# Reordering the first stretch of a 16-head attention kernel, and running its maximum pass 44 items ahead

## The chip, the cores and the metric

One core of one Trainium2 chip. The metric is the device time of the kernel in microseconds (us); the time before is 909.8 us, the median of 3 runs (908.03 to 909.81).

## What is computed

A sequence of 2048 rows of 128 features goes through one pre-norm transformer layer in float32: causal attention with 16 heads of 64, then a linear layer on 8-bit rounded activations.

```python
x = x + attention(layernorm(x), Wq, Wk, Wv, Wo, bo)   # x: (1, 2048, 128); logits / 8, causal, softmax
x = x + ffn(layernorm(x), ternary_weight, bias, act_scale)
# ffn: x_int = clip(round(x / scale), -127, 127); (x_int * scale) @ (ternary_weight - 1).T + bias
```

## The kernel before, in words

Five engines run five programs written out by hand: TensorE (PE) multiplies, VectorE (DVE) reduces, subtracts and adds, ScalarE (ACT) exponentiates and copies out of PSUM, GpSimd (POOL) masks and adds, SyncE (SP) issues every DMA. They meet only through semaphores, and each works strictly in its own order.

Heads come in 8 pairs (A and B). The 2048 queries are four blocks of 512. Three kinds of work run through each pair:

- **Items** (`item`, `ITEM`): the maximum pass. One item is a product of 128 queries with up to 512 keys (L640) and VectorE's maximum over it (L915 for a full chunk, L920 and L921 for a chunk that holds the diagonal). There are 80 per pair: 8, 16, 24 and 32 for blocks 0 to 3. At the last item of a block VectorE makes `row_max`. Items alternate between two banks (`max_0`, `max_1`), so an item on TensorE waits until VectorE has taken the one two before; the earliest ones (`EARLY_ITEMS`, `item_bank`) use four banks, two of which belong to the scores.
- **Units** (`scores`, `exp`, `values`): one unit is 128 keys against a block of queries; 40 per pair, 4, 8, 12 and 16 by block. TensorE makes the scores of both heads (L656, L659), ScalarE the exponentials (L801), GpSimd masks diagonal units (L1181) and adds the sums of the exponentials (L1202, L1206), in blocks 2 and 3 together with VectorE (`add_up_shared`: L942, L946), and TensorE multiplies with the values two units later (L677).
- **Events**: projections `k`, `q`, `v` of the next pair (L551 to L553, L564 to L566; ScalarE's copies L752, L753, VectorE's or GpSimd's remainders L867, L1224), `shift` (the row maxima turned, L585, negated, L765, and sent to `qy` by DMA, L488 and L491), `sum` (L589, then VectorE's chain L890, L894, L898, L906) and `out` (L614).

`all_steps` walks pairs and steps; `at_step` turns step s into a pair and its unit u. `items_at` gives step u the items 2u + `AHEAD` and the next; numbers over 80 are items of the next pair. `FIRST_EVENTS` (first pair) and `EVENTS` (others) say which event follows which unit. Everything up to step 8 of the first pair stands in the list `BEFORE`, which each engine walks with its own meaning of each entry: `ln`, `stats`, `roots`, `norm` are the parts of the first layer norm, `turn` c transposes 512 rows of it and splits them in a high and a low part (L693, L828, L1071), `tw` prepares the second layer's weights, `end` is the remainder of a projection. Before step 8 the list covers items 0 to 53, units 0 to 7. In the last pair, layer norm, rounding and the second layer of finished blocks are woven in (`LAST_EVENTS`, `LAST_ROOTS`, `LAST_WORK`, `LAST_HELP`); the root there needs another table of ScalarE than the exponential. The weights' high and low parts are made by `split_weights` (L377, L379), for the first pair by GpSimd behind `constant_rows(0)`.

## Time and profile before

| | |
|---|---|
| median of 3 runs | 909.8 us |
| the profiled execution | 909.66 us |
| its span, first to last instruction | 907.9 us |
| mean granted TensorE clock | 0.985 |

All readings are of the one profiled execution. Times of instructions are counted from the span's start. In the views by stretch, the length comes first, then each engine's busy time with its instructions, the granted clock as a share of full speed, the DMA engines' share and GB/s. A busy TensorE is not TensorE at its peak: the ends of its matmuls are modelled, and a matmul is drawn over the start of the next. "Idle before" names what ended the idle time.

### The profile page before, as it was taken

To read this page: it belongs to the slowest core of one execution; us is meant where nothing else is said; L and a number is where in the kernel's file an instruction comes from. 1 tells how busy PE (TensorE), PEld (TensorE's weight loads), DVE (VectorE), ACT (ScalarE), POOL (GpSimd) and SP (SyncE) were. 2 spreads that over 40 slices of the span, in tenths; PEclk is the share of its full clock that TensorE was granted. 3 is DMA by queue.
4 is the path that set the end of the run, shared out by engine and by line. 5 is a ranking of instruction groups with operands and counts; after the bars stand their busy time and mean duration, and the time that the engine had idled before them with its cause. 6 is when DMAs were issued, how large, how long until landed. Compare 5 with 4: busy or idle time off the path is not lost.

```text
span 907.9 us, 12855 instructions
## 1 busy us (share of the span) xinstructions
PE 847.5 (93%) x3929; PEld 501.7 (55%) x3929; DVE 742.6 (82%) x1752; ACT 418.6 (46%) x620; POOL 493.2 (54%) x476
## 2 busy tenths in 40 slices
PE   4798999999999999999999999999999999999884
PEld 2555555556555555656566555556565555655443
DVE  7667989787877888888878888889887889868875
ACT  3544444445445434445444454445444444434561
POOL 6655446644466446654467346654367444575460
PEclk9899999999999999999999999999999999999896
DMA  3111110101101120101101120111101011100000
GB/s 94 26 36 34 29 61 21 33 12 24 24 13 50 25 69 2 44 12 24 25 13 49 24 71 2 27 30 24 24 13 27 13 49 45 24 13 0 1 24 23
DMA packets 20228, 26.25 MB, mean 29 GB/s; under 512 B 3264, under 2 KB 11456, under 8 KB 19648
## 3 DMA queue, kind: packets, MB, share of 16 engines
q1 hardware_dynamic: 20160, 25.44, 10.9%
q8 instruction: 31, 0.51, 0.2%
q14 instruction: 37, 0.30, 0.1%
HBM read 3.28 MB, written 1.05 MB: 5 GB/s over the span
## 4 chain that ended last, share of the span: by engine, by line
PE 63%; DVE 21%; issue 8%; ACT 4%; POOL 2%; DMA 1%; DVEq 0%; SPq 0%; ACTq 0%; POOLq 0%
PE o_ps L677 18%; PE max L640 12%; PE st L656 10%; PE st L659 10%; DVE part_max L915 5%; PE misc L614 2%; ACT probs L801 2%; DVE misc L898 2%; DVE junk L921 2%; DVE part_max L920 2%; PE misc L589 2%; POOL acc L1206 2%; DVE acc L942 2%; DVE recip L890 1%; PE misc L564 1%
## 5 line engine op out<-in xcount | busy, mean ns | idle before, releaser
L1206 POOL TENSOR_TENSOR acc<-acc,probs 128x512 f32<-128x512 f32 (+5 forms) x256 | 335.5, 1310 | 217.2 <-ACT probs L801 202.7
L801 ACT ACTIVATE probs<-st 128x1024 f32<-128x1024 f32 (+1 forms) x320 | 281.0, 895 | 361.7 <-PE st L659 356.3
L915 DVE TENSOR_REDUCE part_max<-max 128x1 f32<-128x512 f32 x383 | 253.9, 680 | 45.8 <-PE max L640 43.4
L677 PE MATMUL o_ps<-probs,v 128*64 128x512 f32 (+3 forms) x1280 | 272.0, 544 | 2.5 <-POOL probs L1181 2.4
L946 DVE TENSOR_TENSOR acc<-acc,probs 128x512 f32<-128x512 f32 (+1 forms) x192 | 152.8, 796 | 7.4 <-POOL probs L1181 3.8
L677 PEld LDWEIGHTS o_ps<-probs,v 128*64 128x64 f32 x1280 | 77.2, 136 | 128.0 <-issue 86.6
L1202 POOL TENSOR_TENSOR acc<-probs 128x512 f32<-128x512 f32 (+2 forms) x32 | 54.0, 1689 | 102.5 <-ACT probs L801 102.5
L1181 POOL TENSOR_SCALAR_AFFINE_SELECT probs<-probs 128x256 f32<-128x256 f32 x128 | 58.9, 460 | 56.8 <-ACT probs L801 56.6
L920 DVE TENSOR_REDUCE part_max<-max 128x1 f32<-128x384 f32 (+1 forms) x187 | 76.8, 411 | 6.6 <-PE max L640 6.5
L921 DVE CUSTOM_DVE_ANT_0 junk<-max,mask_qk 128x128 f32<-128x128 f32 x251 | 70.7, 282 | 7.9 <-PE max L640 6.8
L656 PE MATMUL st<-qx_1a,kx_1a 128*128 128x512 f32 (+2 forms) x160 | 61.0, 381 | 2.4 <-DMA qy_1b<-shift 2.1
L656 PE MATMUL st<-qx_0a,kx_0a 128*128 128x512 f32 (+2 forms) x160 | 59.4, 371 | 2.2 <-issue 2.2
L640 PE MATMUL max<-kx_0b,qx_0b 128*128 128x512 f32 (+2 forms) x158 | 55.1, 418 | 5.4 <-DVE part_max L915 4.3
L640 PE MATMUL max<-kx_1b,qx_1b 128*128 128x512 f32 (+2 forms) x160 | 54.4, 413 | 5.1 <-DVE part_max L915 3.8
L656 PE MATMUL st<-qx_1b,kx_1b 128*128 128x512 f32 (+2 forms) x160 | 58.7, 367 | 0.0
L656 PE MATMUL st<-qx_0b,kx_0b 128*128 128x512 f32 (+2 forms) x160 | 58.2, 364 | 0.0
L640 PE MATMUL max<-kx_1a,qx_1a 128*128 128x512 f32 (+2 forms) x160 | 54.4, 409 | 2.4 <-DVE part_max L921 1.1
L640 PE MATMUL max<-kx_0a,qx_0a 128*128 128x512 f32 (+2 forms) x156 | 50.9, 402 | 4.8 <-DVE part_max L915 3.3
L640 PEld LDWEIGHTS max<-kx_1b,qx_1b 128*128 128x128 f32 x160 | 28.3, 188 | 33.3 <-DVE part_max L915 12.4
L640 PEld LDWEIGHTS max<-kx_0b,qx_0b 128*128 128x128 f32 x158 | 28.1, 190 | 33.6 <-DVE part_max L921 11.8
L640 PEld LDWEIGHTS max<-kx_1a,qx_1a 128*128 128x128 f32 x160 | 27.9, 188 | 30.9 <-DVE part_max L921 12.1
L640 PEld LDWEIGHTS max<-kx_0a,qx_0a 128*128 128x128 f32 x156 | 27.3, 192 | 23.3 <-DVE part_max L921 7.3
(192 smaller groups left out, 1342.2 us busy)
## 6 DMA issues: line engine op xcount, KB each, us to landing
v<-xn SPq DMA_DIRECT2D x4, 1024.0 KB, 5.2
kx_0a<-kx_0a SPq DMA_DIRECT2D x16, 128.0 KB, 2.3
kx_0b<-kx_0b SPq DMA_DIRECT2D x16, 128.0 KB, 2.3
kx_1a<-kx_1a SPq DMA_DIRECT2D x16, 128.0 KB, 2.2
kx_1b<-kx_1b SPq DMA_DIRECT2D x16, 128.0 KB, 2.3
x_sb<-in_L_attn_x SPq DMA_DIRECT2D x4, 256.0 KB, 3.6
qy_0a<-qx_0a SPq DMA_DIRECT2D x8, 128.0 KB
qy_0b<-qx_0b SPq DMA_DIRECT2D x8, 128.0 KB
```

The costliest lines, as they stand in the source:

```text
L640: pe.matmul(to[:, 0:w], qx[pair.parity][h][:, BLOCK * b + P * r:BLOCK * b + P * (r + 1)], kx[pair.parity][h][:, BLOCK * ch:BLOCK * ch + w] ...
L656: pe.matmul(to[:, c0:BLOCK], kx[pair.parity][h][:, keys], qx[pair.parity][h][:, BLOCK * b + c0:BLOCK * (b + 1)], start=True, stop=False, s ...
L659: mm = pe.matmul(to[:, c0:BLOCK], ky[pair.parity][h][:, keys], qy[b % 2][h][:, c0:BLOCK], start=False, stop=True, skip_group_check=True)
L677: mm = pe.matmul(o_ps[HEAD * h:HEAD * (h + 1), c0:BLOCK], v_sb[pair.parity][:, j, HEAD * h:HEAD * (h + 1)], probs[u % RING][:, h, c0:BLOCK ...
L801: act.activation(probs[u % RING][:, :, c0:BLOCK], st_ps[u % 2][:, :, c0:BLOCK], ACT.Exp, scale=SCALE).then_inc(probs_done, 1)
L915: dve.tensor_reduce(part_max[:, b, row, ch:ch + 1], logits[:, :], AX.X, ALU.max).then_inc(max_taken, 1)
L920: dve.tensor_reduce(part_max[:, b, row, b:b + 1], logits[:, 0:P * r], AX.X, ALU.max)
L921: dve.tensor_tensor_reduce(out=junk[row % 2][:, :], in0=logits[:, P * r:P * (r + 1)], in1=mask_qk[:, :], scale=1.0, scalar=LOWEST, op0=ALU ...
L946: dve.tensor_tensor(to[:, c0:BLOCK], to[:, c0:BLOCK], probs[u % RING][:, B, c0:BLOCK], ALU.add).then_inc(acc_shared, 1)
L1181: pool.affine_select(out=tile, in_=tile, compare_op=ALU.is_ge, fill=0.0, base=0, pattern=[[0, 2], [1, P]], channel_multiplier=-1).then_inc ...
L1202: pool.tensor_tensor(to[:, :, c0:BLOCK], probs[(u - 1) % RING][:, heads, c0:BLOCK], probs[u % RING][:, heads, c0:BLOCK], ALU.add).then_inc ...
L1206: pool.tensor_tensor(to[:, :, c0:BLOCK], to[:, :, c0:BLOCK], probs[u % RING][:, heads, c0:BLOCK], ALU.add).then_inc(acc_pool, 1)
```

## The change

Seven edits, all in the order or the place of work; nothing is computed differently.

1. `AHEAD` 38 becomes 44, and `BEFORE` covers items 0 to 59 instead of 0 to 53 before step 8.
2. The weights of the first pair are split by VectorE, right behind `ln`; GpSimd waits for that before its memsets `constant_rows(0)`.
3. The statistics of rows 512 to 2047 are cut in two: block 1 before `turn` 0, blocks 2 and 3 behind it. `end k` 0 comes before `norm` 1, `v` 0 and `v` 1 come before `k` 1.
4. A dummy exponential ("warm") stands behind items 0 to 3 on ScalarE.
5. Only items 0 to 7 use four banks (before: 0 to 13), and unit 0 stands behind item 11 instead of item 13.
6. The rest of `BEFORE` puts one projection, unit or value product between two items; `sum` 0 stands behind item 53, unit 7 behind item 55, `end sum` behind unit 7, then items 56 to 59.
7. In both tables `shift` of block 3 moves from step 21 to 19 and `shift` of the next pair's block 1 from 34 to 32; in `EVENTS` `q` 2 goes from 19 to 21 and `v` 5 from 32 to 33; in `FIRST_EVENTS` `k` and `q` of the next pair move.

```diff
-AHEAD = 38
+AHEAD = 44
...
 FIRST_EVENTS = {
-    6: ("sum", 0, 0), 8: ("shift", 0, 2), 9: ("k", 1, 0), 10: ("v", 1, 0), 11: ("q", 1, 0), 12: ("out", 0, 0),
-    13: ("k", 1, 1), 14: ("sum", 0, 1), 16: ("v", 1, 1), 17: ("q", 1, 1), 18: ("out", 0, 1), 19: ("k", 1, 2), 20: ("v", 1, 2),
-    21: ("shift", 0, 3), 22: ("v", 1, 3), 24: ("v", 1, 4), 25: ("q", 1, 2), 26: ("sum", 0, 2), 28: ("v", 1, 5),
-    29: ("k", 1, 3), 30: ("out", 0, 2), 31: ("shift", 1, 0), 33: ("q", 1, 3), 34: ("shift", 1, 1),
+    1: ("v", 0, 6), 2: ("sum", -1, 3), 4: ("out", -1, 3), 5: ("v", 0, 7), 6: ("sum", 0, 0), 8: ("shift", 0, 2),
+    9: ("k", 1, 0), 10: ("v", 1, 0), 11: ("q", 1, 0), 12: ("out", 0, 0), 13: ("k", 1, 1), 14: ("sum", 0, 1),
+    16: ("v", 1, 1), 17: ("q", 1, 1), 18: ("out", 0, 1), 19: ("shift", 0, 3), 20: ("v", 1, 2), 21: ("k", 1, 2),
+    22: ("v", 1, 3), 23: ("k", 1, 3), 24: ("v", 1, 4), 25: ("q", 1, 2), 26: ("sum", 0, 2), 28: ("v", 1, 5),
+    29: ("q", 1, 3), 30: ("out", 0, 2), 31: ("shift", 1, 0), 32: ("shift", 1, 1),
 }
...
 EVENTS = {
...
-    16: ("v", 1, 0), 17: ("k", 1, 2), 18: ("out", 0, 1), 19: ("q", 1, 2), 20: ("v", 1, 1), 21: ("shift", 0, 3),
+    16: ("v", 1, 0), 17: ("k", 1, 2), 18: ("out", 0, 1), 19: ("shift", 0, 3), 20: ("v", 1, 1), 21: ("q", 1, 2),
     22: ("v", 1, 2), 24: ("v", 1, 3), 25: ("k", 1, 3), 26: ("sum", 0, 2), 28: ("v", 1, 4),
-    29: ("q", 1, 3), 30: ("out", 0, 2), 31: ("shift", 1, 0), 32: ("v", 1, 5), 34: ("shift", 1, 1),
+    29: ("q", 1, 3), 30: ("out", 0, 2), 31: ("shift", 1, 0), 32: ("shift", 1, 1), 33: ("v", 1, 5),
 }
...
 BEFORE = [
-    ("ln", 0), ("stats", 1), ("turn", 0), ("roots", 1), ("k", 0), ("q", 0), ("norm", 1), ("end", "k", 0),
-    ("turn", 1), ("v", 0), ("end", "q", 0), ("k", 1), ("tw", 0), ("items", 0, 4), ("q", 1), ("items", 4, 8),
-    ("end", "k", 1), ("turn", 2), ("v", 1), ("shift", 0), ("end", "q", 1), ("turn", 3), ("k", 2), ("items", 8, 10),
-    ("q", 2), ("items", 10, 12), ("end", "k", 2), ("items", 12, 14), ("unit", 0), ("end", "q", 2),
-    ("items", 14, 16), ("v", 2), ("items", 16, 18), ("unit", 1), ("values", 0), ("items", 18, 20), ("v", 3),
-    ("items", 20, 22), ("unit", 2), ("values", 1), ("items", 22, 24), ("k", 3), ("items", 24, 26), ("shift", 1),
-    ("unit", 3), ("values", 2), ("end", "k", 3), ("items", 26, 28), ("q", 3), ("items", 28, 30), ("end", "q", 3),
-    ("items", 30, 32), ("values", 3), ("items", 32, 34), ("v", 4), ("items", 34, 36), ("unit", 4),
-    ("items", 36, 38), ("v", 5), ("items", 38, 40), ("unit", 5), ("values", 4), ("items", 40, 42), ("v", 6),
-    ("items", 42, 44), ("v", 7), ("items", 44, 46), ("unit", 6), ("values", 5), ("items", 46, 48), ("sum", 0),
-    ("items", 48, 50), ("unit", 7), ("items", 50, 52), ("end", "sum", 0), ("items", 52, 54),
+    ("ln", 0), ("split", 0), ("stats", 1), ("turn", 0), ("stats", 2), ("k", 0), ("roots", 1), ("q", 0), ("v", 0),
+    ("end", "k", 0), ("norm", 1), ("end", "q", 0), ("turn", 1), ("v", 1), ("k", 1), ("tw", 0), ("items", 0, 4),
+    ("warm", 0), ("q", 1), ("items", 4, 8), ("end", "k", 1), ("turn", 2), ("shift", 0), ("end", "q", 1),
+    ("turn", 3), ("k", 2), ("items", 8, 10), ("q", 2), ("items", 10, 12), ("end", "k", 2), ("unit", 0),
+    ("items", 12, 14), ("v", 2), ("end", "q", 2), ("items", 14, 16), ("unit", 1), ("items", 16, 18), ("values", 0),
+    ("items", 18, 20), ("v", 3), ("items", 20, 22), ("unit", 2), ("items", 22, 24), ("values", 1),
+    ("items", 24, 26), ("shift", 1), ("unit", 3), ("items", 26, 28), ("k", 3), ("items", 28, 30), ("values", 2),
+    ("end", "k", 3), ("items", 30, 32), ("q", 3), ("items", 32, 34), ("values", 3), ("end", "q", 3),
+    ("items", 34, 36), ("unit", 4), ("items", 36, 38), ("v", 4), ("items", 38, 40), ("unit", 5),
+    ("items", 40, 42), ("values", 4), ("items", 42, 44), ("v", 5), ("items", 44, 46), ("unit", 6),
+    ("items", 46, 48), ("values", 5), ("items", 48, 50), ("v", 6), ("items", 50, 52), ("v", 7), ("items", 52, 54),
+    ("sum", 0), ("items", 54, 56), ("unit", 7), ("end", "sum", 0), ("items", 56, 60),
 ]
...
-EARLY_ITEMS = [k for e in BEFORE[:BEFORE.index(("unit", 0))] if e[0] == "items" for k in range(e[1], e[2])]
+EARLY_ITEMS = list(range(8))
...
+                elif e[0] == "warm":
+                    act.activation(warm[:, :], eps[:, :], ACT.Exp)
...
+                elif e[0] == "split":
+                    split_weights(dve, Pair(0))
                 elif e[0] == "stats":
-                    for c in range(1, BLOCKS):
+                    for c in range(e[1], e[1] + 1 if e[1] == 1 else BLOCKS):
...
+            pool.wait_ge(w_done, 1)
             constant_rows(0)
             pool.wait_ge(consts, 3)
-            split_weights(pool, Pair(0))
-            pool.wait_ge(w_done, 1)
```

## Rows read from the trace of the kernel before

**Rows 1.** The page: span, and busy time of each engine (share of the span).

```profile
span 907.9 us, 12855 instructions
PE 847.5 (93%) x3929; PEld 501.7 (55%) x3929; DVE 742.6 (82%) x1752; ACT 418.6 (46%) x620; POOL 493.2 (54%) x476
```

**Rows 2.** Busy time by stretch: PE, PEld, DVE, ACT, POOL; last, VectorE's `part_max` alone.

```profile
40.00:60.00 20.00, 17.78 (x85) 10.74 (x83) 13.97 (x41) 9.65 (x20) 13.22 (x12) 1.00 0.18 41
...
94.40:198.40 104.00, 100.57 (x457) 58.08 (x455) 88.90 (x205) 47.60 (x67) 58.27 (x56) 1.00 0.13 33
198.40:303.70 105.30, 104.14 (x502) 63.07 (x502) 87.10 (x203) 51.50 (x81) 57.19 (x56) 1.00 0.10 24
...
38.00:69.10 31.10, 18.99 (x46) 1.00 0.12 27
```

**Rows 3.** Timeline of the first 20 us: start, duration (of all merged), instruction, idle before.

```profile
5.29 1.80 POOL L1152 MEMSET ky_0b<- 64x2048 f32 x1
...
7.85 1.26 POOL L379 TENSOR_TENSOR w_split<-w_raw,w_split 128x512 fp32r<-128x512 f32 x1
...
6.25 2.95 DVE L366 TENSOR_SCALAR xn<-x_sb,mean_var,inv 128x128 f32<-128x128 f32 x4
9.11 2.67 DVE L964 BATCH_NORM_STATS2 stats<-x_sb 128x6 f32<-128x128 f32 x12
11.82 0.69 DVE L1071 TENSOR_TENSOR xT_lo<-st,xT_hi 128x512 fp32r<-128x512 f32 x1
...
14.63 1.11 DVE L366 TENSOR_SCALAR xn<-x_sb,mean_var,inv 128x128 f32<-128x128 f32 x4
...
17.57 0.69 DVE L1071 TENSOR_TENSOR xT_lo<-st,xT_hi 128x512 fp32r<-128x512 f32 x1 [0.53 <-ACT xT_hi L828]
...
12.57 0.79 PE L551 MATMUL max<-xT_hi,w_split 128*128 128x512 f32 x1 [2.14 <-DVE xT_lo L1071]
```

**Rows 4.** Timeline around unit 0.

```profile
33.00 0.08 DVE L921 DVE_READ_ACCUMULATOR2_ANT part_max<- 128x1 f32 x1
...
33.19 0.47 PE L656 MATMUL st<-qx_0a,kx_0a 128*128 128x512 f32 x1 [1.91 <-issue]
...
38.05 1.08 PE L677 MATMUL o_ps<-probs,v 128*64 128x512 f32 x4
...
32.18 1.28 ACT L801 ACT_TABLE_LOAD   x1
34.57 1.02 ACT L801 ACTIVATE probs<-st 128x1024 f32<-128x1024 f32 x1 [1.11 <-PE st L659]
```

**Rows 5.** Busy time and clock of three short stretches, columns as in rows 2.

```profile
34.00:37.00 3.00, 3.00 (x12) 2.62 (x11) 1.36 (x4) 1.32 (x3) 1.19 (x2) 0.50 0.00 0
...
72.00:76.00 4.00, 3.90 (x19) 2.08 (x19) 2.54 (x9) 0.33 (x2) 2.79 (x3) 1.00 0.00 0
...
840.00:843.00 3.00, 3.00 (x12) 1.49 (x11) 1.97 (x7) 1.33 (x3) 1.39 (x3) 0.50 0.02 5
```

**Rows 6.** Timeline: two later waits of TensorE before step 8.

```profile
45.76 0.27 PE L585 MATMUL misc<-ident,row_max 128*8 128x128 f32 x1 [0.78 <-ACT yT L835]
...
71.69 0.98 PE L640 MATMUL max<-kx_0a,qx_0a 128*128 128x512 f32 x2 [1.48 <-DVE part_max L915]
```

**Rows 7.** Timeline of the last pair, where block 3 of the units begins.

```profile
835.38 1.28 ACT L774 ACT_TABLE_LOAD   x1
...
837.15 1.28 ACT L801 ACT_TABLE_LOAD   x1
...
839.58 0.77 PE L656 MATMUL st<-qx_1a,kx_1a 128*128 128x512 f32 x1 [2.15 <-DMA qy_1b<-shift]
```

**Rows 8.** Timeline near 94 us: one shared addition on both engines.

```profile
94.11 2.95 POOL L1206 TENSOR_TENSOR acc<-acc,probs 128x512 f32<-128x512 f32 x2 [2.85 <-ACT probs L801]
...
94.26 1.68 DVE L946 TENSOR_TENSOR acc<-acc,probs 128x512 f32<-128x512 f32 x1
97.47 0.68 DVE L946 TENSOR_TENSOR acc<-acc,probs 128x512 f32<-128x512 f32 x1
```

## The prediction, as put on record

> **What bounds the kernel now.** I read the page first: TensorE is busy for 847.5 us of 907.9, VectorE for 742.6 [rows 1]. Then the busy time by stretch. A pair that projects values for two pairs takes 105.3 us with TensorE busy for 104.14; one that does not takes 104.0 us with 100.57 busy [rows 2]. So seven eighths of the kernel are bound by TensorE's work, which the change leaves as it is, and what idles there is 1.2 us in one kind of pair and 3.4 us in the other. Before step 8 it is otherwise: from 40 to 60 us TensorE is busy for 17.78 of 20 us while VectorE has 13.97 [rows 2]; each waits for the other in turn. So I went through the timeline up to 75 us and from 820 us on, looking for waits of TensorE and for what they wait for. The reader should look at the bracket at the end of a TensorE row, and at the granted clock behind it.
>
> The execution that was traced took 909.66 us, its span is 907.9, so 1.8 us lie around the span; the median of the runs, 909.8, is 0.1 above it. I take gains from 909.66.
>
> **Start (edits 2 and 3).** The four normalising steps of block 0 take 2.95 us [rows 3], the same four 1.11 us for block 1 [rows 3]. The first lie beside GpSimd's memset (to 7.09 us), its cast and its subtraction (7.85 to 9.11) [rows 3], all three gone from there when GpSimd waits for the split. So they end at about 7.4 us instead of 9.2. VectorE now pays for the split: the cast is bounded by one normalising step of 128 columns (0.28) and by four (1.11), I take 0.5, nearer to the subtraction of the same width; the subtraction of 512 columns is 0.69 as in xT_lo. Then 4 of the 12 statistics (2.67/12 = 0.22 each, 0.9), then xT_lo at 9.4 instead of 11.82. The projection of k 0 starts at 10.2 instead of 12.57 [rows 3]: 2.4 us earlier. Where does that lead go? VectorE next has 8 statistics (1.8) and 12 aggregations (0.9), to 12.8; then the two remainders of k 0 (1.4), which stood behind the normalising of block 1 and now stand ahead of it, to 14.2; then the inverses (four small instructions between the roots and 14.63, 0.9) and four steps (1.11), to 16.2, where before it was 15.74. From there TensorE's turn (1.1), ScalarE's copy (0.6) and xT_lo of block 1, at 18.1 instead of 17.57 [rows 3]. The remainders of q 0 are then done already, which took 1.4 us behind xT_lo before. The first items come at 19.8 instead of 19.95. Of 2.4 us, **0.1** is left; bounds 0 and 2.4. GpSimd's memsets (4.6 us), moved to 8.6, end at 13.3 and are needed at unit 0, 30 us in; its normalising of blocks 2 and 3 starts 0.5 us later, and still ends before block 3 is turned, which comes behind items 0 to 7. SP's queue gets nothing new here. From the first item to 28.6 us VectorE is busy without a gap and keeps its order, so nothing is gained. The dummy exponential costs ScalarE a table load of 1.28 us (and 0.2 for itself) at about 20.9 us; behind it queue the copies of q 1, whose remainder VectorE reaches at 26.5: hidden, by some 3 us.
>
> **Unit 0 (edits 4 and 5).** TensorE idles for 1.91 us before unit 0 [rows 4]. It waits until VectorE has taken item 13 (the last of it at 33.08 us), since items 0 to 13 use the scores' banks. With 8 early items it can go at once behind item 11, at about 31.2. The first exponential started at 34.57 behind its scores; its table load had ended at 33.46. With the load gone it can start at about 32.2, when ScalarE has its copies of q 2 done. The granted clock is 0.50 from 34 to 37 us [rows 5], the lower level, 1.2 GHz, right behind that wait, so more is at stake than the wait. I follow both engines to the first product with values, in both kernels behind item 17: VectorE, which before had nothing to take from 33.1 us until unit 0 and the next items were through TensorE, takes items 12 to 17 (0.3 to 0.75 each, 3.5 us) from 32.5 on and is at item 17 at about 35.4; TensorE's own work up to there, at the full clock, is shorter. So the product starts at 35.4 instead of 38.05 [rows 4]: **2.6**. Bounds: 1.9, the wait alone, and 3.9, with the whole of the slow stretch (3.6 us at half speed, 1.8, and some 0.2 more).
>
> **The rest of the first stretch (edit 6).** At 45.76 TensorE waits for 0.78 us, for ScalarE's copies of k 3, before the turn of the row maxima [rows 6]; unit 3 now stands there and k 3 behind it: **0.8**, bounds 0 and 1.6, as some six short waits of 0.3 may go or come. At 71.69 it waits for 1.48 us [rows 6], since VectorE has items and the four steps of the sums (2.4 us) at once. The new order keeps the four steps behind unit 7, then has four items with nothing of TensorE's between them. With two banks TensorE does items 56 and 57, waits for the four steps, then follows VectorE item by item. I take **-0.5**; bounds +1.5 (the wait gone) and -1.5 (a second one as long).
>
> **44 ahead (edits 1 and 7).** Six items move from the last pair to the first stretch. Each is about 0.25 us of TensorE (a quarter of the 1.08 of four products as wide [rows 4]) and 0.55 of VectorE (18.99 us of maxima for the 34 items that TensorE starts from 38 to 69.1 us [rows 2]). On TensorE that is 1.4 to 1.5 us more before step 8 and 1.4 less in steps 18 to 20 of the last pair, where TensorE has no gap: **0**; bounds +1.4 (absorbed in the waits before step 8) and -1.4. In the pairs between, each step has the same number of items, scores, products and sums; only kinds change: the eight cheap diagonal items of block 0 move from steps 21 to 24 to steps 18 to 21, under the remainders of k at step 18, and q moves from step 19 to 21. I take 0.1 us per pair, **0.7**; bounds: the gaps' sum of some 16 us is out of reach as most of it hangs on the sums' steps, so +4, and -7 by the rival below. SP sends the row maxima two steps earlier; no one waits there but in the last pair.
>
> **Last pair.** At 839.58 TensorE has waited 2.15 us for the DMA of the row maxima of block 3 [rows 7]. With `shift` at step 19 they are there. But what is late next? ScalarE loads the root's table (835.38), takes roots, loads the exponential's (837.15, to 838.43) and only then does unit 22's exponential (0.43), on which the scores of unit 24 wait as well. Without the shift's own 0.25 us in that chain, they go at 838.8 instead of 839.58: **0.75**; bounds 0.25 and 2.15. Behind the wait the clock is 0.50 from 840 to 843 [rows 5]. A wait of 1.48 us near 71 was followed by 1.00 from 72 to 76 [rows 5, 6]; the wait that is left is 1.4 us. So I expect the full clock, and unit 24's scores in 0.95 us instead of 1.9, less what ScalarE hides: **0.8**; bounds 0 and 1.7.
>
> **Sum.** 0.1 + 2.6 + 0.8 - 0.5 + 0 + 0.7 + 0.75 + 0.8 = 5.25 us. 909.66 - 5.25 = **904.4 us**.
>
> **A rule against the change.** At 94.26 VectorE's shared addition takes 1.68 us, where the next takes 0.68; GpSimd's addition had begun 0.15 us before it [rows 8]. Other items ahead of an addition change which of the two begins first, and one that begins second costs 1.0 us more; the sum above counts none, the first rival counts one per pair.
>
> The Trainium skill ("SBUF — State Buffer", section "Who interferes with whom") says that a VectorE instruction with two SBUF inputs and a GpSimd instruction that reads SBUF exclude each other until the first has ended. By that rule, the trace agrees.
>
> **Rivals.**
> - *Slower, by blocked additions.* VectorE reaches its addition just behind GpSimd's in one more place per pair, where TensorE then waits for items. Price 1.68 - 0.68 = 1.0 us [rows 8], over 7 pairs 7 us: 909.66 - 5.25 + 7 = 911.4. It decides from 1.0 us per pair on (5.25 + 1.8 over 7). For it: VectorE has 88.9 us of 104 in such a pair [rows 2]. Against it: where VectorE is late already, its addition starts later and ends with the same release. Chance 0.08.
> - *Given back before step 8.* The list's new part has six more items, and each runs at VectorE's pace; the gain at unit 0 shrinks to the wait alone (1.9), the sums cost 1.5, and the clock behind 839 us falls as before. 0.1 + 1.9 + 0.4 - 1.5 + 0.7 + 0.5 = 2.1 us: 907.5. For it: VectorE ends the old list in arrears [rows 6]. Chance 0.17.
> - *The lead carries.* The 2.4 us at k 0 survive through block 1, because its normalising is not behind the remainders of k 0 in fact, or these are hidden; and the pairs gain 0.4 us each. 5.25 + 2.3 + 2.1 = 9.65: 900.0. For it: everything up to the first item is one chain on VectorE. Chance 0.17.
> - *Forecast*, 904.4, its own range 902 to 906.8: 0.54. Outside all four: 0.04.
>
> The range reaches to the second and third cases: 900.0 to 908.0 (0.1 left out on each side). About 0.2%, 1.8 us, is what a measurement can tell from no change; 909.8 less that is 908.0. Faster 0.85, same 0.07, slower 0.08: the slower case and part of the fourth for slower, the edge of the second for same.
>
> **What would show it.** In the profile after: k 0's first matmul near 10.2 us and the first item near 19.8; unit 0's scores near 31.3 with no wait, and the first product with values near 35.4; granted clock 1.00 from 34 to 37; no DMA named in the wait near 835, but ScalarE's exponential; the distance from one pair's 94 us place to the next within 0.3 us of 104.0 and 105.3. If that distance grows by 1 us, the slower case holds. If the first item comes at 17.5, the third does.

## The result, and the profile after

The changed kernel took 901.23 us (median of 4 runs, 900.01 to 901.69) where the kernel before took 908.91 beside it: a ratio of 0.9914, 95% interval 0.9896 to 0.9931, so 7.7 us less by the medians where 5.25 were forecast. The execution that was traced took 900.78 us against 909.66, which is 8.9 us less. The page of the kernel after, its first lines:

```profile
span 899.1 us, 12859 instructions
PE 846.0 (94%) x3929; PEld 500.0 (56%) x3929; DVE 750.2 (83%) x1754; ACT 419.1 (47%) x621; POOL 497.7 (55%) x474
```

TensorE's busy time is 1.5 us under that of [rows 1], and VectorE's is 7.6 us above it, for 1.1 us of splitting and little else that is new. So VectorE spent more time in its instructions, and the kernel was still faster. That was the first sign that what counts may be not how long VectorE is held up but where.

The timeline of the kernel after (start, duration of all merged, instruction, idle before), at the places that answer to [rows 3, 4, 6, 7]:

```profile
6.17 1.11 DVE L368 TENSOR_SCALAR xn<-x_sb,mean_var,inv 128x128 f32<-128x128 f32 x4
7.20 0.42 DVE L379 CAST w_split<-w_raw 128x512 fp32r<-128x512 f32 x1
7.65 0.69 DVE L381 TENSOR_TENSOR w_split<-w_raw,w_split 128x512 fp32r<-128x512 f32 x1
9.25 0.69 DVE L1077 TENSOR_TENSOR xT_lo<-st,xT_hi 128x512 fp32r<-128x512 f32 x1
...
10.00 0.80 PE L553 MATMUL max<-xT_hi,w_split 128*128 128x512 f32 x1 [1.48 <-DVE xT_lo L1077]
...
19.56 0.78 PE L642 MATMUL max<-kx_0a,qx_0a 128*128 128x256 f32 x2
...
30.02 0.39 PE L658 MATMUL st<-qx_0a,kx_0a 128*128 128x512 f32 x1
...
31.18 1.03 ACT L803 ACTIVATE probs<-st 128x1024 f32<-128x1024 f32 x1
...
34.73 1.08 PE L679 MATMUL o_ps<-probs,v 128*64 128x512 f32 x4
...
65.34 1.02 ACT L803 ACTIVATE probs<-st 128x1024 f32<-128x1024 f32 x1 [2.69 <-PE st L661]
...
68.52 1.04 PE L642 MATMUL max<-kx_0a,qx_0a 128*128 128x512 f32 x2 [2.51 <-DVE part_max L919]
...
71.18 1.02 ACT L803 ACTIVATE probs<-st 128x1024 f32<-128x1024 f32 x1 [4.81 <-PE st L661]
...
301.31 3.25 POOL L1211 TENSOR_TENSOR acc<-acc,probs 128x512 f32<-128x512 f32 x2 [2.91 <-ACT probs L803]
301.34 0.66 DVE L950 TENSOR_TENSOR acc<-acc,probs 128x512 f32<-128x512 f32 x1
...
823.16 0.27 PE L587 MATMUL misc<-ident,row_max 128*8 128x128 f32 x1 [0.78 <-DVE x_sb L1000]
...
831.63 0.47 PE L658 MATMUL st<-qx_1a,kx_1a 128*128 128x512 f32 x1 [1.61 <-ACT probs L803]
```

The first product with values comes 3.3 us earlier than in [rows 4], at 34.73. Unit 7's exponential starts at 65.34, unit 8's only at 71.18, and between them stands a wait of 2.51 us that takes the place of the 1.48 of [rows 6]. At 301.3, VectorE's addition and GpSimd's start 0.03 us apart and VectorE's takes 0.66 us.

The next view is the busy time by stretch of the kernel after, columns as in [rows 2]:

```profile
34.00:37.00 3.00, 2.89 (x15) 1.47 (x13) 1.91 (x8) 0.81 (x1) 2.77 (x5) 1.00 0.00 0
70.00:72.00 2.00, 2.00 (x7) 1.07 (x7) 0.81 (x6) 0.82 (x1) 0.00 (x0) 0.50 0.00 0
...
831.00:834.00 3.00, 2.31 (x13) 1.27 (x14) 1.79 (x7) 1.81 (x4) 2.19 (x4) 1.00 0.00 0
```

The granted clock is full where [rows 5] had 0.50 twice, and it is 0.50 (1.2 GHz) right behind the new wait.

**Where the time went.** The start of each unit's exponential is the mark by which two kernels are compared, because all of them do the same 320. In the kernel before these starts are 34.57 (unit 0), 70.24 (unit 8), 93.94 (unit 16 of the first pair) and 819.62 (unit 16 of the last), and the span ends at 907.9. The table gives each run's difference to that, in us. The column for unit 16 of the last pair, less the one for unit 16 of the first, is what the seven pairs between give.

| kernel | unit 0 | unit 8 | unit 16 | unit 16, last pair | end |
|---|---|---|---|---|---|
| after | -3.38 | +0.94 | -0.55 | -6.90 | -8.88 |
| x3: new first stretch, 38 ahead | -2.41 | -3.47 | -5.04 | -5.10 | -6.26 |
| x2: 44 ahead alone | -0.14 | +6.25 | +5.24 | -3.31 | -5.96 |
| x1, z2: after, old event tables (twice) | -1.89, -2.89 | +1.46, +1.46 | -0.87, -0.06 | -9.46, -8.64 | -11.11, -11.20 |
| x4: split on GpSimd | -0.11 | +4.32 | +2.11 | -4.38 | -6.36 |
| y4: unit 0 behind item 13 | +0.58 | +3.42 | +1.03 | -5.60 | -7.40 |
| y1: memset at the wrong addition | -0.19 | -0.35 | -0.30 | +0.14 | -0.79 |
| z1: memset at the right addition | -0.16 | -0.94 | +0.72 | -5.02 | -6.15 |
| y2: after, memset on VectorE | -2.07 | +2.53 | +0.29 | -2.65 | -3.34 |
| y3, z3: x1 with earlier sums (twice) | -1.41, -2.13 | +2.81, +0.84 | +0.45, -1.54 | -8.11, -10.29 | -8.72, -10.85 |
| z4: x3 with two more items ahead | -2.77 | -3.79 | -5.39 | -16.08 | -17.78 |

Each row is one execution, and the rows of kernels traced twice say how far one can be trusted. Those of x1 and z2 lie 1.0 us apart at unit 0 and 0.8 at unit 16, those of y3 and z3 2.0 us apart at units 8 and 16 and 2.1 at the end. What the seven pairs give repeats far better: 8.59 and 8.59 for x1 and z2, 8.56 and 8.75 for y3 and z3.

### The profile page after: what moved, and what is told of

It is laid out like the page before. It is cut to its first block, busy times and chain, and to the rows that moved or that the text cites. A ratio compares the mean times of both kernels' runs of the same rounds, so it can differ in the third digit from the quotient of the medians.

```text
span 899.1 us, 12859 instructions
## 1 busy us (share of the span) xinstructions
PE 846.0 (94%) x3929; PEld 500.0 (56%) x3929; DVE 750.2 (83%) x1754; ACT 419.1 (47%) x621; POOL 497.7 (55%) x474
## 4 chain that ended last, share of the span: by engine, by line
PE 69%; DVE 17%; issue 6%; ACT 4%; POOL 3%; DMA 0%; DVEq 0%; ACTq 0%; POOLq 0%
PE o_ps L679 20%; PE max L642 14%; PE st L661 11%; PE st L658 11%; DVE part_max L919 4%; PE misc L616 3%; POOL acc L1211 2%; PE misc L591 2%; ACT probs L803 2%; DVE acc L946 1%; PE misc L566 1%; PE misc L553 1%; DVE acc L950 1%; DVE recip L894 1%; PE misc L554 1%
## 5 line engine op out<-in xcount | busy, mean ns | idle before, releaser
L950 DVE TENSOR_TENSOR acc<-acc,probs 128x512 f32<-128x512 f32 (+1 forms) x192 | 160.8, 837 | 8.0 <-POOL probs L1186 3.9
L1186 POOL TENSOR_SCALAR_AFFINE_SELECT probs<-probs 128x256 f32<-128x256 f32 x128 | 61.4, 480 | 54.5 <-ACT probs L803 53.9
L924 DVE TENSOR_REDUCE part_max<-max 128x1 f32<-128x256 f32 (+1 forms) x188 | 76.6, 407 | 9.2 <-PE max L642 8.5
L642 PE MATMUL max<-kx_0a,qx_0a 128*128 128x512 f32 (+2 forms) x158 | 54.1, 418 | 3.7 <-DVE part_max L919 2.5
L642 PE MATMUL max<-kx_0b,qx_0b 128*128 128x512 f32 (+2 forms) x158 | 53.3, 403 | 1.0 <-DVE part_max L919 0.6
L642 PEld LDWEIGHTS max<-kx_0a,qx_0a 128*128 128x128 f32 x158 | 27.8, 192 | 26.0 <-DVE part_max L919 12.4
```

The source lines that it names most:

```text
L642: pe.matmul(to[:, 0:w], qx[pair.parity][h][:, BLOCK * b + P * r:BLOCK * b + P * (r + 1)], kx[pair.parity][h][:, BLOCK * ch:BLOCK * ch + w] ...
L924: dve.tensor_reduce(part_max[:, b, row, b:b + 1], logits[:, 0:P * r], AX.X, ALU.max)
L950: dve.tensor_tensor(to[:, c0:BLOCK], to[:, c0:BLOCK], probs[u % RING][:, B, c0:BLOCK], ALU.add).then_inc(acc_shared, 1)
L1186: pool.affine_select(out=tile, in_=tile, compare_op=ALU.is_ge, fill=0.0, base=0, pattern=[[0, 2], [1, P]], channel_multiplier=-1).then_inc ...
```

## The experiments

**x1, x2, x3: the parts of the change.** x1 is the kernel after with both event tables as before (edit 7 undone).

```diff
-    16: ("v", 1, 0), 17: ("k", 1, 2), 18: ("out", 0, 1), 19: ("shift", 0, 3), 20: ("v", 1, 1), 21: ("q", 1, 2),
+    16: ("v", 1, 0), 17: ("k", 1, 2), 18: ("out", 0, 1), 19: ("q", 1, 2), 20: ("v", 1, 1), 21: ("shift", 0, 3),
```

> The changed kernel with both event tables as before (edit 7 undone): shift of block 3 at step 21, q 2 of the next pair at 19. The two traces show that each pair from the second to the seventh ends 0.7 to 1.2 us earlier after the change, 5.9 us in all, nearly all of it between units 16 and 24, where I had put 0.1 per pair. Theory A (cheap diagonal items under the k and q remainders, by 44 ahead alone): the pairs keep their gain and only the last pair loses, as its wait for the row maxima's DMA comes back: 902 to 903 us. Theory B (q moved away from the remainder of k at step 18): the pairs' gain goes with the tables, 906 to 908 us.

Measured: 900.38 us, ratio 0.9901 (0.9884 to 0.9919), below both forecasts. That the pairs keep their gain, as theory A has it, held; that the last pair loses did not. Edit 7 gains nothing; the pairs give 8.6 us without it and 6.35 with it.

x2 is the kernel before with six more items at the end of its list.

```diff
-AHEAD = 38
+AHEAD = 44
...
-    ("items", 48, 50), ("unit", 7), ("items", 50, 52), ("end", "sum", 0), ("items", 52, 54),
+    ("items", 48, 50), ("unit", 7), ("items", 50, 52), ("end", "sum", 0), ("items", 52, 60),
```

> The kernel before with AHEAD 44 and nothing else but six more items at the end of the list before step 8. Theory A: the pairs gain 5 to 6 us here too, the last pair 1.4 (no items in steps 18 to 20), and the six items cost 2 to 4 us before step 8 (1.4 of TensorE and VectorE's pace): 903.5 to 906 us against 908.9. Theory B: the pairs gain nothing, 908 to 911 us.

Measured: 904.87 us, ratio 0.9956 (0.9942 to 0.997), within theory A's range. It is 6.25 us late at unit 8, and the seven pairs give back 8.55.

x3 is the new first stretch without the six items, and the old tables.

```diff
-AHEAD = 44
+AHEAD = 38
...
-    ("sum", 0), ("items", 54, 56), ("unit", 7), ("end", "sum", 0), ("items", 56, 60),
+    ("sum", 0), ("unit", 7), ("end", "sum", 0),
```

> The new first stretch alone: AHEAD 38, old tables, items 0 to 53 in the new order. If the first stretch is worth what the exponentials show at unit 6 (5.9 us) and the sums' steps take back as before (the wait of 1.5 us stays), it is 904 to 906 us. If most of it goes back before step 8 even without the six items, as VectorE sets the pace there, 907 to 908.5.

Measured: 904.05 us, ratio 0.9945 (0.993 to 0.996). It leads by 5.04 us at unit 16 and by 5.10 seven pairs later. So a lead won at the start is kept whole and gives nothing more, and all that the pairs gain belongs to `AHEAD`.

**x4 and y4: two parts of the start.** x4 is the kernel after with the split on GpSimd.

```diff
-    ("ln", 0), ("split", 0), ("stats", 1), ("turn", 0),
+    ("ln", 0), ("stats", 1), ("turn", 0),
...
-            pool.wait_ge(w_done, 1)
             constant_rows(0)
             pool.wait_ge(consts, 3)
+            split_weights(pool, Pair(0))
+            pool.wait_ge(w_done, 1)
```

> The changed kernel with the split of the first pair's weights on GpSimd again (edit 2 undone), and the memsets ahead of it. k 0 then starts near 12.3 instead of 10.0 us. By my step (of 2.4 us only 0.1 to 0.2 reach the first item) the time stays within 1 us of the changed kernel, 901 to 902. If the lead does carry, it is 2 us slower, 903.

Measured: 902.29 us, ratio 0.9929 (0.9908 to 0.9951). Timeline of x4, the split and TensorE behind it:

```profile
7.87 1.26 POOL L381 TENSOR_TENSOR w_split<-w_raw,w_split 128x512 fp32r<-128x512 f32 x1
...
11.92 0.80 PE L553 MATMUL max<-xT_hi,w_split 128*128 128x512 f32 x1 [1.48 <-DVE xT_lo L1077]
...
21.56 0.78 PE L642 MATMUL max<-kx_0a,qx_0a 128*128 128x256 f32 x2
```

With the split on GpSimd the first item comes at 21.56, 2.0 us behind the kernel after and 1.6 behind the kernel before. So the new order of edit 3 costs some 1.6 us by itself, and edit 2 gives some 2.0 in that order; other traces of either list put the first item up to 0.5 us elsewhere. By the end of the kernel nothing of it is shown: the medians are 1.1 us apart and the two intervals overlap.

y4 is the kernel after with unit 0 behind item 13 and 14 early items again.

```diff
-    ("turn", 3), ("k", 2), ("items", 8, 10), ("q", 2), ("items", 10, 12), ("end", "k", 2), ("unit", 0),
-    ("items", 12, 14), ("v", 2), ("end", "q", 2), ("items", 14, 16), ("unit", 1), ("items", 16, 18), ("values", 0),
+    ("turn", 3), ("k", 2), ("items", 8, 10), ("q", 2), ("items", 10, 12), ("end", "k", 2), ("items", 12, 14),
+    ("unit", 0), ("v", 2), ("end", "q", 2), ("items", 14, 16), ("unit", 1), ("items", 16, 18), ("values", 0),
...
-EARLY_ITEMS = list(range(8))
+EARLY_ITEMS = list(range(14))
```

> The changed kernel with unit 0 behind item 13 again and items 0 to 13 on four banks (edit 5 undone; the dummy exponential stays). By my step the wait before unit 0 (1.9 us) and the slow stretch behind it come back, 2 to 3.5 us at the exponential of unit 1, and what is left at the end is at most that: 903 to 904.5 us. If VectorE's pace before step 8 hides it, the exponential of unit 8 stands where it does in the changed kernel, within 1 us, and the time too: 901 to 902 us.

Measured: 902.76 us, ratio 0.9935 (0.9913 to 0.9956). Its trace is 2.5 us behind that of the kernel after at unit 8 and 1.5 behind at the end. The intervals of the two overlap, and the median lies between the two forecasts, so what edit 5 is worth at the end, if anything, is not shown.

**y1, z1, y2: who begins first.** Why do the pairs gain? The timeline of the kernel before at the place in the third pair that answers to [rows 8]:

```profile
303.45 2.95 POOL L1206 TENSOR_TENSOR acc<-acc,probs 128x512 f32<-128x512 f32 x2 [2.85 <-ACT probs L801]
303.60 1.68 DVE L946 TENSOR_TENSOR acc<-acc,probs 128x512 f32<-128x512 f32 x1
...
306.53 0.90 PE L640 MATMUL max<-kx_0b,qx_0b 128*128 128x512 f32 x2 [1.08 <-DVE part_max L915]
```

GpSimd begins 0.15 us first, VectorE's addition takes 1.68 us instead of 0.68, the maxima behind it come late, and TensorE waits 1.08 us. In the kernel after other items stand ahead of VectorE's addition, and both additions begin at 301.3. If that is the cause, a short instruction put ahead of one of the two must turn the gain on or off. y1 tried it in the kernel before, with a memset (added work, nothing else changed).

```diff
+        nap = sb("nap", [P, 2 * P])
...
+                    if j == 2 and b in SHARED:
+                        pool.memset(nap[:, :], 0.0)
                     pool.tensor_tensor(to[:, :, c0:BLOCK], to[:, :, c0:BLOCK], probs[u % RING][:, heads, c0:BLOCK],
```

> The kernel before, with one thing more: GpSimd clears a scratch tile of 128x256 (about 0.3 us) ahead of its third shared addition of blocks 2 and 3 (unit 14 and unit 26 of each pair), nothing is taken away. In the trace of before, VectorE's addition there begins 0.15 us behind GpSimd's and takes 1.68 us; after the change it begins level with it and takes 0.66, and TensorE's wait of 1.1 us behind it shrinks to 0.3. Theory: 44 ahead gains 0.65 us per pair only because VectorE comes first there. Then this kernel is faster than before though it does more: 16 blocked additions become unblocked, each worth up to 1.1 us where TensorE waits behind it (once or twice per pair): 6 to 12 us, 897 to 903 us. Rival (the kinds of items set VectorE's load, the block is a side effect): no change, 909 us.

Measured: 908.94 us, ratio 1.0 (0.999 to 1.0011), against the expectation. The timeline of y1 tells why:

```profile
299.17 0.31 POOL L1208 MEMSET nap<- 128x256 f32 x1 [0.81 <-ACT probs L802]
299.44 1.27 POOL L1209 TENSOR_TENSOR acc<-acc,probs 128x512 f32<-128x512 f32 x1
299.85 1.41 DVE L943 TENSOR_TENSOR acc<-probs 128x512 f32<-128x512 f32 x1
...
303.31 2.94 POOL L1209 TENSOR_TENSOR acc<-acc,probs 128x512 f32<-128x512 f32 x2 [2.60 <-ACT probs L802]
303.71 1.42 DVE L947 TENSOR_TENSOR acc<-acc,probs 128x512 f32<-128x512 f32 x1
```

GpSimd runs one unit ahead of VectorE. The memset delayed GpSimd's addition at 299.44; the one that blocks VectorE at 303.71 belongs to the next unit and was left as it was. The run left the place in question blocked and says nothing on the theory. It shows how long a block lasts, though: GpSimd's addition ends at 300.71 and VectorE's, begun meanwhile, at 301.26. The pair behind it ends at 304.58 (the first of GpSimd's two takes 1.27 us) and 305.13. In the kernel before it is 304.72 and 305.27, so VectorE's ends 0.55 us behind GpSimd's each time, however late it began. z1 puts the same memset ahead of the next unit's addition, once per pair:

```diff
+                    if j == 3 and b == 2:
+                        pool.memset(nap[:, :], 0.0)
```

> The kernel before (AHEAD 38, its own lists), with a GpSimd memset of 128x256 (0.31 us in the run y1) ahead of one addition only, that of the unit with j 3 of query block 2 (unit 15). In the kernel before GpSimd starts this addition at 303.45 and VectorE its own of unit 14 at 303.60, which then takes 1.68 us instead of 0.68, and TensorE waits 1.08 us for VectorE's part_max at 306.5. With the memset GpSimd's addition would start near 303.72, after VectorE's. Theory A (the pairs' gain of AHEAD 44 is that this addition of VectorE is no longer behind GpSimd's): VectorE's addition near 303.6 takes 0.66 to 0.7 us, GpSimd's behind it up to 0.7 more, TensorE's wait at 306.5 falls under 0.5, and the kernel gains 0.3 to 0.6 us per pair, 2 to 4.5 us in all: 905 to 907 against a before of 909. Theory B (the gain comes from the longer lead as such, whoever starts first): no gain, 908.8 to 909.8. A partial outcome would be a gain in every other pair only (about 1.0 us per two pairs, 906).

Measured: 903.57 us (5 runs), ratio 0.993 (0.9918 to 0.9943). Timeline of z1, same place:

```profile
302.65 0.31 POOL L1208 MEMSET nap<- 128x256 f32 x1 [2.83 <-ACT probs L802]
302.81 0.66 DVE L947 TENSOR_TENSOR acc<-acc,probs 128x512 f32<-128x512 f32 x1
302.92 3.12 POOL L1209 TENSOR_TENSOR acc<-acc,probs 128x512 f32<-128x512 f32 x2
...
304.72 0.91 PE L641 MATMUL max<-kx_0b,qx_0b 128*128 128x512 f32 x2
```

VectorE begins first by 0.11 us, takes 0.66, and TensorE's wait behind it is gone. Seven pairs give 5.74 us from one added memset of 0.31 us per pair, where the six more items gave 8.6 with the old tables and 6.35 with the new. All of it comes at this place, which VectorE reaches as the exponential of unit 16 starts: between units 16 and 20 z1 gains 0.84 us per pair on average, and every four units behind that agree with the kernel before within 0.01 us. By the medians z1 is 6.1 us faster than the kernel before, more than the 2 to 4.5 expected.

The blocked time itself did not go away, it moved on by one unit. Means over pairs 2 to 7 of VectorE's additions of units 14 and 15: 1.69 and 0.68 us in the kernel before, 0.66 and 1.60 in z1, 0.66 and 1.39 in the kernel after.

y2 does the reverse: it delays VectorE in the kernel after (added work again).

```diff
+                    if j == 2 and b in SHARED:
+                        dve.memset(nap[:, :], 0.0)
```

> The reverse on the changed kernel: VectorE clears 128x64 (0.1 us) ahead of the same additions. Theory: it now comes second at unit 14, the addition takes 1.6 us again and TensorE's wait is back: 0.6 to 0.7 us per pair, 5 us in all, 906 us, from 1.6 us of added work. Rival: only the added 16 x 0.1 us of VectorE, at most 1.6, so 901 to 903 us.

Measured: 904.68 us, ratio 0.9951 (0.9933 to 0.9969), 3.5 us slower than the kernel after for sixteen memsets of 0.11 us, 1.8 us in all. That is between the two forecasts, so up to half of the loss may be the added work. Timeline of y2:

```profile
303.13 2.95 POOL L1214 TENSOR_TENSOR acc<-acc,probs 128x512 f32<-128x512 f32 x2 [2.90 <-ACT probs L804]
303.26 0.11 DVE L952 MEMSET nap<- 128x64 f32 x1
303.31 1.65 DVE L953 TENSOR_TENSOR acc<-acc,probs 128x512 f32<-128x512 f32 x1
...
306.21 1.09 PE L643 MATMUL max<-kx_0b,qx_0b 128*128 128x512 f32 x2 [0.96 <-DVE part_max L920]
```

The blocked addition and the wait of about 1 us are back (units 14 and 15 take 1.66 and 0.68 us on average), and the pairs give 2.94 us instead of 6.35.

The waits of TensorE (engine, line, waited for; us in total, times, longest) from 198 to 785 us tell how much of this a wait shows. In the kernel before:

```profile
PE max L640 <- DVE part_max L915: 6.7, 8, 1.1
PE misc L564 <- DVE o_norm L906: 2.5, 6, 0.5
PE max L640 <- DVE part_max L921: 1.3, 6, 0.3
```

In the kernel after:

```profile
PE max L642 <- DVE part_max L919: 4.6, 8, 1.1
PE misc L616 <- DVE ky_1b L871: 1.9, 3, 0.6
PE misc L566 <- DVE o_norm L910: 1.3, 3, 0.4
```

That is 10.5 us before, 7.8 after (5.9 in z1, 9.9 in y2, 7.4 in z4). In z1 the fall of 4.6 us is nearly all of the 4.8 that its exponentials gain over that stretch. In the kernel after the fall of 2.7 is half of 5.4, and in z4 3.1 is a third of 8.55. Pauses too short for this view hold a part of the rest. From unit 16 of the second pair to unit 0 of the last, TensorE is idle for 12.4 us of 583.1 before, 8.2 of 577.7 after and 7.2 of 574.5 in z4. What then remains, 1.2 us after and 3.4 in z4, is time in which TensorE is drawn as busy (570.7 before, 569.5, 567.3), with the granted clock 1.00 in all three; it was not taken apart.

**y3, z3: earlier sums.** x1 with `sum` 0 ahead of items 44 and 45 and units 6 and 7 spread behind it, to shorten the wait of 2.51 us.

```diff
-    ("items", 46, 48), ("values", 5), ("items", 48, 50), ("v", 6), ("items", 50, 52), ("v", 7), ("items", 52, 54),
-    ("sum", 0), ("items", 54, 56), ("unit", 7), ("end", "sum", 0), ("items", 56, 60),
+    ("sum", 0), ("items", 44, 46), ("unit", 6), ("end", "sum", 0), ("items", 46, 48), ("values", 5),
+    ...
+    ("v", 6), ("items", 52, 54), ("unit", 7), ("items", 54, 56), ("v", 7), ("items", 56, 60),
```

> A candidate: the changed kernel with the old event tables, and the sums of block 0 made earlier in the list, behind item 43, VectorE's four steps behind unit 6, and a projection or a unit between every two later items. In the changed kernel TensorE waits 2.5 us at 66 us for VectorE, which has the four steps and four items at once, and runs at half clock for 3 us behind it; the exponential of unit 8 is 0.9 us later than before although that of unit 6 was 5.9 earlier. If that bunching is the cause, 3 to 4 us come back: 896.5 to 898 us against 900.4 with the old tables alone. If VectorE's total of work is what binds before step 8, under 1 us comes back, 899.5 to 901.

Measured: 898.59 us, ratio 0.988 (0.9858 to 0.9901), an interval that overlaps that of x1. So both were run again side by side.

> The kernel of x1 once more (the kernel after with both event lists as before), beside the next one on the same chip, to say which of the two is the better. From x1: 900.4 us, 0.988 to 0.992 of the kernel before.

> The kernel of y3 once more (x1 with the sums of block 0 two items earlier, ahead of items 44 and 45, and V blocks 5 to 7 behind it): y3 gave 898.6 us with an interval that overlaps x1's. If its shorter wait ahead of step 8 is real it is 1 to 2.5 us below the kernel of x1 here; if it was a matter of the clock's place, the two agree within 1 us.

Measured: 899.08 us, ratio 0.9885 (0.9872 to 0.9899), for x1's kernel and 899.01 us, ratio 0.989 (0.9877 to 0.9904), for y3's. The earlier sums are worth nothing that can be measured. They did shorten the wait, from 2.51 us (z2) to 1.57 (z3), but left the last four items in a row. So the sums' steps ahead of those items are not what the six items cost. The other reading that was on record, that VectorE's total of work binds before step 8, expected under 1 us back, and that is what came out; it was not tested apart from the row.

**z4: amount or place.** x3 with two items more, not six.

```diff
-AHEAD = 38
+AHEAD = 40
...
-    ("sum", 0), ("unit", 7), ("end", "sum", 0),
+    ("sum", 0), ("items", 54, 56), ("unit", 7), ("end", "sum", 0),
```

> The run x3 (the new first stretch, AHEAD 38, old event lists; 904.05 us) with the maximum pass 40 items ahead instead of 38: two more items before step 8, all later items two earlier. Theory A (where the additions fall against the items decides, so the gain is a matter of place and not of amount): the pairs' gain over x3 is either near none (0.3 us or less per pair) or near all of that of 44 (1 us per pair), not a third of it. Theory B (the lead as such, a third of it for two of six items): 0.3 to 0.4 us per pair, 2 us by the end. Cost before step 8: 44 paid 4.5 us by unit 8 over x3, of which 3 us are its six items; two items cost 1 us if nothing waits, 2 if the wait for the sums' steps is met again. In numbers: A with none 904.5 to 906, A with all 898.5 to 900, B 903 to 904.

Measured: 892.29 us (892.1 to 894.31, 5 runs), ratio 0.9821 (0.9807 to 0.9834). This beats both kernels, the one after by some 9 us. Timeline of z4 near step 8:

```profile
65.53 1.94 ACT L802 ACTIVATE probs<-st 128x1024 f32<-128x1024 f32 x2 [2.68 <-PE st L660]
...
69.10 1.04 PE L641 MATMUL max<-kx_0a,qx_0a 128*128 128x512 f32 x2 [0.18 <-DVE part_max L918]
```

Unit 8's exponential follows unit 7's in the same row, since no item stands between the two units. The two items cost nothing before step 8 (-3.79 at unit 8 where x3 has -3.47), and the seven pairs give 10.7 us, more than the 8.6 that six items gave with the same tables. So the gain of the pairs does not grow with the number of items ahead; it depends on where they fall. Theory A named its two outcomes as "near none" or "near all"; it came out above both, so how much a given place gives is not something I can foretell.

What VectorE's long additions cost in all does not decide it. The groups of that instruction from 200 to 800 us (count | busy, mean ns | idle before), first of the kernel before, then of the kernel after, then of z4, where three fewer fall into these 600 us:

```profile
L946 DVE TENSOR_TENSOR acc<-acc,probs 128x512 f32<-128x512 f32 x107 | 94.5, 883 | 0.0
```

```profile
L950 DVE TENSOR_TENSOR acc<-acc,probs 128x512 f32<-128x512 f32 x107 | 99.4, 929 | 0.2
```

```profile
L949 DVE TENSOR_TENSOR acc<-acc,probs 128x512 f32<-128x512 f32 x104 | 85.7, 824 | 0.2
```

The kernel after has more blocked time than the kernel before and is faster; z1 has 875 ns a piece, hardly less than before, and gains 5.74 us. A blocked addition costs the kernel where TensorE has to wait for it, as at unit 14, and nothing that shows where it does not, as at unit 15 in z1.

## Why the prediction came out as it did

The direction and the range held, and the time fell 3.2 us below the number. Set against the steps, several were off, and in part they cancelled.

- **Start: 0.1 forecast, 0.1 shown** (0.4 in this pair of traces). The normalising steps ended at 7.28 (7.4 forecast) and took 1.11 us, as they do for block 1 [rows 3]; the cast took 0.42 (0.5 forecast), the subtraction 0.69, `k` 0 began at 10.00 (10.2) and the first item at 19.56 (19.8). Over the eight traces that share the new list up to there (after, x1, x3, y2, y3, z2, z3, z4) the first item comes at 19.8 on average, over the four with the old list (before, x2, y1, z1) at 19.9. That the 2.4 us would be eaten by the new order is what x4 shows.
- **Unit 0: 2.6 forecast, 3.3 shown in this pair of traces** (34.73 for 38.05), **1.9 on average.** There was no wait ahead of its scores, at 30.02, and the full clock behind it, as forecast, and in this trace TensorE could go 1.2 us earlier than the 31.2 of the step. But over the same eight traces the first product with values comes at 35.6 (35.4 forecast), and over the four with the old list at 37.5. Of these four, two have the clock at 0.50 behind the wait (38.05 and 37.70 us) and two, x2 and z1, at 1.00 (37.2 both). So the traced execution of before was the slowest of its kind and that of after the fastest; what the step had wrong is that it took the low clock behind the wait as given.
- **k 3 behind unit 3: 0.8 forecast, 1.5 shown, and 1.1 where nothing was counted.** The exponentials of the kernel after lead those of before by 3.31 us at unit 2, 4.84 at unit 3, 4.85 at unit 5 and 5.92 at unit 6. The first rise is at the wait for `k` 3 [rows 6]; the second is where one piece of work now stands between two items, and no run took it apart. Both rises stand in the averages of the eight and the four traces too, 1.5 and 1.1.
- **Sums' steps and the six items before step 8: -0.5 and -1.4 forecast, -4.5 shown** (kernel after against x3 at unit 16, -0.55 against -5.04). This is the first term that was mis-sized. I let TensorE do "items 56 and 57", wait and then follow VectorE; it waited 2.51 us, beyond my bound, and the clock behind it was 0.50 from 70 to 72. The clock is not the reason: x1, with the full clock there, is 4.2 us behind x3 at unit 16, and z2, with 0.50, 5.0. Unit 7 starts at 65.34 (after), 65.85 (x3) and 65.53 (z4), so items 54 and 55 cost nothing; the whole loss comes with items 56 to 59. The four steps of the sums ahead of them are not the reason either, as y3 and z3 moved these away and gained nothing. What sets the price, the row of four items or VectorE's total of work, stays open.
- **Pairs: 0.7 forecast, 6.35 shown.** The largest miss. The distances between units 16 of neighbouring pairs are 103.3 and 104.4 us at first, for 104.04 and 105.3 before, outside the 0.3 us that I had allowed. The step also put most of TensorE's idle time out of reach because it "hangs on the sums' steps"; in the waits of the kernel before, 8.0 us of 10.5 name a maximum and 2.5 `o_norm`, the sums' last step. I had written the mechanism down as a rule against the change and as the first rival, "blocked additions", and had read it one way only: other items ahead of an addition could make one more of them second. But the addition of [rows 8] was itself one that began second, by 0.15 us. A shift of the items could take that away as easily as add another, and it took that one away. z1 shows it alone, in the kernel before, and y2 turns a part of it back, 3.4 us of which up to 1.5 is its own memsets. The Trainium skill ("SBUF — State Buffer", section "Who interferes with whom") says that such a VectorE instruction contends with a GpSimd instruction that reads SBUF, and these runs agree: VectorE's addition takes 0.66 us (z1) where it took 1.68 (before) and 1.65 (y2) where it took 0.66 (after), with one short memset added each time.
- **Last pair: 0.75 and 0.8 forecast, and 1.4 for six items fewer; about 2.0 shown of 2.95** (the clock's 0.8 is the next item). The wait fell from 2.15 to 1.61, 0.54 us, and ScalarE's exponential is named in it, not the DMA, as forecast. But x1, with `shift` at step 21, waits 1.70 for the DMA in the same place: edit 7 is worth 0.09 there, and the rest came with `AHEAD`. The step named the wrong edit. `shift` at step 19 has a price as well, the new wait of 0.78 us at 823.16, ahead of the row maxima. With 0.9 to 1.2 us for the clock, that leaves 0.3 to 0.5 of the 1.4 for the items, by single traces. How far to trust them: from unit 16 of the last pair to the end, x1 gains 1.65 us and z2 2.56, and they are one kernel.
- **The clock behind that wait: 0.8 forecast, 0.9 to 1.2 shown, for another reason.** I took the clock's fall [rows 5] to follow from a wait of 2.15 us and not from 1.4. y1 had the same wait, and the full clock behind it. The row of its timeline and the stretch behind it (columns as in [rows 2]):

```profile
839.69 0.47 PE L657 MATMUL st<-qx_1a,kx_1a 128*128 128x512 f32 x1 [2.15 <-DMA qy_1b<-shift]
```

```profile
840.00:843.00 3.00, 3.00 (x18) 2.05 (x17) 2.09 (x8) 2.11 (x5) 1.51 (x3) 1.00 0.02 5
```

x3 and z1 waited 2.15 us too and kept the full clock. The other way round, y3 and z3 waited only 1.70 us there, as x1 and z2 did, and theirs alone fell to 0.50 behind it. So the length of the wait did not decide, and the 0.50 of [rows 5] was a matter of the execution and not of the edit. From unit 16 of the last pair to the end, y1 gains 0.93 us on before, x3 1.16 and z1 1.13, with that wait unchanged. So of the 8.9 us between the two profiles about 0.9 are the clock's, and the 8.0 left are near the 7.7 of the medians.

The sum as shown: 5.1 for the first stretch (x3), -4.5 for the six items in it, 6.35 in the pairs, 2.0 in the last pair (about 0.9 of it the clock's), 8.9 in all. Of the rivals, "the lead carries" named a time (900.0) nearer to the result than the forecast's, and was wrong in its mechanism: the lead at `k` 0 did not reach the first item. "Given back before step 8" was right about the place and the sign there, and too small by 3 us. The rival on the slower side had the right mechanism with the wrong sign.

**What stays open:** where the part of the pairs' gain lies that no pause of TensorE shows (1.2 us after, 3.4 in z4); what makes items 56 to 59 cost 4.2 to 5.0 us; why z4's place gives 10.7 us and 44 ahead gives 8.6 with the same tables; and whether edit 7's loss of 2.2 us in the pairs (x1 and z2 against the kernel after) is one of blocked additions too, which its longer additions (99.4 us against 91.9 in x1) suggest and no run isolates.

## What to carry to other kernels

When two engines share a resource by who begins first, look at every place where they begin within 0.2 us of each other and price both outcomes: such a place can be lost by a change, and one that is lost already can be won by any change, even by an added memset. The gain is there only if the bound engine waits behind that place, since the block may just move on to the next. Work moved ahead of a hand-written border can be free in a small amount and dear in a larger one: two items cost nothing that shows, six cost 4.2 to 5.0 us, and moving the sums' steps away from them brought nothing back. Whether work of the bound engine between the last four would help was not run. Try the smaller amount first (40 ahead gave 892.3 us; 44 gave 901.2, and 899.1 to 900.4 with the same tables as 40). A term that rests on the clock in one stretch of one execution should not be counted until a second execution shows it.

## What the runs showed of the hardware

- In an addition of 128x512 with both engines at it, 0.1 us in the start decides 1.0 us: begun 0.15 or 0.18 us behind GpSimd's, VectorE's takes 1.68 or 1.65 us; begun 0.11 us ahead of it or 0.03 us behind it (301.34 against 301.31), it takes 0.66. A blocked one ends 0.55 us behind the end of GpSimd's first addition (305.27 for 304.72 before, 305.13 for 304.58 in y1, 304.96 for 304.41 in y2), so 0.40 us behind GpSimd's start it still takes 1.42 (y1).
- The same kernel, twice: x1 and z2 differ by 1.0 us at unit 0 (-1.89 and -2.89), y3 and z3 by 2.0 at unit 8 (2.81 and 0.84) and 2.1 at the end, while the seven pairs between repeat within 0.2. Differences of single profiles before step 8 say little below 2 us.
- A TensorE wait of 2.15 us was followed by the granted clock 0.50 in one execution (before) and by 1.00 in three others of neighbouring kernels (y1, x3, z1). A wait of 1.70 us in the same place was followed by 1.00 in x1 and z2 and by 0.50 in y3 and z3.
